# Identity products into unread banks at more places of TensorE's program

### Which function is being tuned?

```python
x = x + _L0_attn_a_ref(_layernorm(x), ...)   # causal attention, 16 heads of 8, rotary
x = x + _L0_ffn_ref(_layernorm(x), ...)      # 8 experts, 2 chosen for each token
x = x + _L0_attn_b_ref(_layernorm(x), ...)   # spectral mixing by FFT, gates, then an MLP
x = x + _L0_ffn_ref(_layernorm(x), ...)      # the experts again
```

```python
logits = jnp.einsum('btd,ed->bte', x, Wr)
probs = jax.nn.softmax(logits / TEMPERATURE, axis=-1)
topk_vals, topk_idx = jax.lax.top_k(probs, TOPK)
...
h = jax.nn.silu(jnp.einsum('btd,efd->btef', x, W1))
y = jnp.einsum('btef,edf->bted', h, W2)
out = jnp.einsum('bte,bted->btd', gate, y)
```

### Which lines change?

`unread(bank, n)` issues n products of the 128x128 float32 identity with itself repeated to 512 columns. The change calls it at nine places in the two programs of TensorE, copies the helper into the second block, and splits two loops so that a call can stand ahead of tile 17. The banks are ones that nobody reads at the time; no result depends on the products.

```diff
--- before.py
+++ after.py
@@ -943,6 +943,8 @@
             def expert(i):
                 experts.tensor(pe, i, i % 4)
 
+            pe.wait_ge(s_ar, NA * UNITS)
+            unread(0, 11)
             for t in range(TPB):
                 pv(UNITS - 1, t)
             router.ranks(pe, 2)
@@ -967,7 +969,12 @@
             router.totals(pe, 2)
             expert(10)
             expert(11)
-            over_slot_tiles(pe, lambda i, u: experts.tensor(pe, i, u), begin=12)
+            for i in range(12, FIRST[2]):
+                expert(i)
+            pe.wait_ge(s_tc, 6 * B)
+            unread(4, 5)
+            over_slot_tiles(pe, lambda i, u: experts.tensor(pe, i, u), begin=FIRST[2])
+            unread(4, 20)
 
         @block.vector
         def _(dve):
@@ -2165,6 +2172,13 @@
 
         @block.tensor
         def _(pe):
+            def unread(bank, n):
+
+                for _ in range(n):
+                    pe.matmul(ps[:, bank, :].rearrange("p (k n) -> p k n", n=P), c["ident"][:, :], bc(c["ident"][:, :], TPB, 1),
+                              start=True, stop=True)
+
+            unread(7, 5)
             pe.wait_ge(weights_loaded, 16 * (len(w) - 1))
             def transposed(b):
                 pe.wait_ge(s_xh, TPB * (b + 1))
@@ -2365,19 +2379,26 @@
             out(3)
             router.ranks(pe, 1)
             pe.wait_ge(s_tc2, B)
+            unread(5, 3)
             router.totals(pe, 0)
             router.transposes(pe, 2)
             router.logits(pe, 2)
+            unread(5, 3)
             router.transposes(pe, 3)
+            unread(5, 3)
             router.ranks(pe, 2)
             router.totals(pe, 1)
             router.logits(pe, 3)
             pe.wait_ge(s_x, B)
+            unread(5, 11)
             expert(0)
             router.ranks(pe, 3)
             expert(1)
             router.totals(pe, 2)
-            over_slot_tiles(pe, lambda i, u: experts.tensor(pe, i, u), begin=2)
+            for i in range(2, FIRST[2]):
+                expert(i)
+            unread(2, 2)
+            over_slot_tiles(pe, lambda i, u: experts.tensor(pe, i, u), begin=FIRST[2])
 
 
 def constants():
```

### Where does the old version spend its time?

One profiled execution on the slowest core, in us unless ns is written; L12 is line 12 of the kernel. 1 busy time (PEld: TensorE's weight loads), 2 busy tenths in 40 slices (PEclk: granted clock), 3 DMA queues, 4 the chain that ended last, 5 costly groups with the idle time before them and its releaser, 6 DMA issues. The chain is left out here.

```text
span 607.9 us, 12219 instructions
## 1 busy us (share of the span) xinstructions
PE 501.3 (82%) x3527; PEld 348.4 (57%) x3528; DVE 385.8 (63%) x1296; ACT 234.9 (39%) x480; POOL 318.0 (52%) x368
## 2 busy tenths in 40 slices
PE   2998999999989956978995589899979745969990
PEld 1444554545545425967994344644547634969990
DVE  3787978887797836752447539641684687424464
ACT  1232676767666832432442133101032222424440
POOL 1347258943266566485555664057150475785552
PEclk9999999999999978997999589899989956999996
DMA  7067122224222113444445000000000012332254
GB/s 197 21 196 227 41 61 95 80 76 141 84 71 67 42 48 100 117 120 105 114 127 158 11 0 0 1 1 1 0 1 0 19 44 71 86 93 75 70 158 114
DMA packets 46520, 46.11 MB, mean 76 GB/s; under 512 B 8661, under 2 KB 39952, under 8 KB 46320
## 3 DMA queue, kind: packets, MB, share of 16 engines
q1 hardware_dynamic: 36384, 30.70, 18.7%
q0 software_dynamic: 4544, 9.35, 4.5%
q10 hardware_dynamic: 5536, 5.38, 2.9%
HBM read 31.68 MB, written 15.12 MB: 77 GB/s over the span
## 5 line engine op out<-in xcount | busy, mean ns | idle before, releaser
L1265 ACT ACTIVATE store<-ps 128x512 f32<-128x512 f32 x160 | 90.3, 596 | 40.7 <-PE ps L817 40.3
L1037 DVE TENSOR_REDUCE at_mx<-ps 128x1 f32<-128x512 f32 (+1 forms) x128 | 72.8, 616 | 13.9 <-PE ps L804 13.5
L475 POOL DMA_INDIRECT expert_rows<-r_rows,r_sloti x64 | 62.9, 983 | 30.5 <-issue 16.3
L802 PE MATMUL ps<-at_hats 72*128 72x512 bf16 (+3 forms) x256 | 67.7, 302 | 5.0 <-DVE at_mx L1037 3.3
L1351 POOL TENSOR_SCALAR_AFFINE_SELECT store<-store 128x512 f32<-128x512 f32 x64 | 38.8, 633 | 45.1 <-ACT store L1265 45.0
L817 PE MATMUL ps<-at_hats 74*128 74x512 bf16 (+3 forms) x256 | 60.3, 299 | 1.5 <-DMA at_hats<-at_mT 1.2
L611 POOL DMA_INDIRECT expert_results<-at_vall x39 | 39.5, 1012 | 36.6 <-DVE at_vall L553 21.6
L611 POOL DMA_INDIRECT expert_results<-store x39 | 39.1, 1002 | 31.8 <-DVE store L553 21.2
L834 PE MATMUL ps<-store,at_vext 128*32 128x128 f32 (+3 forms) x512 | 48.5, 456 | 5.6 <-POOL store L1351 5.6
L804 PE MATMUL ps<-c_mask_q_bf,c_ident_bf 128*128 128x128 bf16 x256 | 49.8, 220 | 0.0
L585 PE MATMUL ps<-at_vall,at_hats 128*128 128x128 f32 x312 | 44.1, 287 | 3.9 <-issue 2.0
(11 more groups left out here) (310 smaller groups left out, 1033.0 us busy)
## 6 DMA issues: line engine op xcount, KB each, us to landing
at_hats<-parts SPq DMA_DIRECT2D x48, 96.0 KB
at_hats<-parts SPq DMA_DIRECT2D x16, 288.0 KB
moe_w<-moe_w_dram SPq DMA_DIRECT2D x8, 512.0 KB, 4.5
store<-ssm_tables_dram SPq DMA_DIRECT2D x35, 86.0 KB
at_vall<-expert_rows SPq DMA_DIRECT2D x39, 64.5 KB
store<-expert_rows SPq DMA_DIRECT2D x39, 64.5 KB
at_hats<-expert_results SPq DMA_DIRECT2D x8, 256.0 KB, 4.0
sm_gates<-expert_results SPq DMA_DIRECT2D x8, 256.0 KB, 3.6
```

The source lines that it names most:

```text
L475: pool.indirect_dma_start(self.xs_dram[:, :], bass.IndirectOffsetOnAxis(self.sloti[:, n, k:k + 1], 0), self.rows[:, k, n, :], None).then_i ...
L802: pe.matmul(bankA(n)[:, col:col + (t + 1) * P], hatq[0:MROW, slot, h, t * P:(t + 1) * P], hatk[0:MROW, slot, h, 0:(t + 1) * P], start=True ...
L1037: m = dve.tensor_reduce(mx[:, u % 2, t, h:h + 1], bankA(n)[:, 0:(t + 1) * P], AX.X, ALU.max)
L1265: act.activation(pt[:, u % 2, j // 2, S * (j % 2):S * (j % 2 + 1)], bankB(n), ACT.Exp).then_inc(s_e, 1)
```

### How long did it take before?

| | |
|---|---|
| time, median of three (lowest to highest) | 606.55 us (605.21 to 611.51) |
| the profiled execution: its time, its span | 609.65 us, 607.9 us |
| mean granted TensorE clock | 0.933 |
| busy share of PE, DVE, POOL, ACT | 82%, 63%, 52%, 39% |
| clock, PE busy in 220 to 222 us (behind attention) | 0.50, 0.00 us |
| clock, PE busy in 280 to 282 us (tile 17, first layer) | 0.53, 1.33 us |
| clock, PE busy in 344 to 346 us (start of phase two) | 0.50, 2.00 us |
| clock, PE busy in 490 to 492 us (second routing) | 0.50, 1.49 us |
| clock, PE busy in 546 to 548 us (tile 17, second layer) | 0.59, 1.08 us |

### What happened to the run time?

The kernel now needs 1.4% more time.

The change made the kernel slower. Over ten timed runs it took 617.63 us (median, 615.47 to 625.12) against 610.65 us for the kernel before on the same chips; the ratio is 1.0145, with a 95% interval of 1.0105 to 1.0185, so about +8.8 us (0.0145 x 610). The ratio compares fast executions alone and so is not that of the two medians, which stand 7.0 us apart. I had forecast 609.7 us and a range that ended at 614, from a start of 606.55 us; on that start the ratio gives 615.3 us, outside the range too.

What follows compares the result with a forecast made beforehand. TensorE was taken to bound the kernel through attention and the long runs of expert tiles. Phase one 0, between the phases +4.2, second routing +0.3, second tile 17 -1.4: +3.1 us, 609.7 us, range 603.5 to 614.

Steps and rivals of the forecast that it cites:

- The price of one product: Each added identity product was put at 0.86 us; eleven at 9.4 us, twenty at 17.1 us, five at 4.3 us.
- The barrier: Between the phases: twenty products hold TensorE until 343.8 us, so the barrier opens 6.4 us later.
- the first transposes: Start of phase two: five more products behind the barrier put them at 349.5 instead of 340.1 us, 9.4 us later.
- What the higher clock returns in phase two: After the barrier: full clock halves the half-speed products until 355 us and returns 5.2 us, leaving net +4.2 us.
- The second routing: Eleven products ahead of the second layer's first expert: 2.4 us late, 2.1 us given back, +0.3 us.
- Phase one: Calls behind attention and ahead of the first tile 17: delays and clock gains sum to about zero.
- the second tile 17: Phase two, filler ahead of tile 17: gives 1.4 us back.
- the attention products: Last products behind attention in phase one: start 3.9 us later behind eleven added products, run about 1 us shorter.
- the fourth group's transposes: Phase one, routing after attention: half-speed products around 234 us give back 1.7 us, so the fourth group slips by 1.3 us.
- the remaining calls: Calls other than those around the barrier and the eleven: zero for phase one, -1.4 us for the second tile 17.

Runs made afterwards that it cites:

- the pair: Only the twenty products at the end of phase one and the five at the start of phase two, against the kernel before: ratio 1.0121, 616.87 us.

### Why was the prediction wrong?

The main cause of the loss is the call of twenty products at the end of phase one. TensorE used to be done 12.07 us before the barrier between the phases opened; the twenty last 17.33 us, TensorE becomes the last to arrive, and all engines start phase two 6.61 us later. With these twenty alone the kernel took 615.08 us against 608.90, ratio 1.0105 (1.0068 to 1.0143), which is +6.4 us; with ten in the same place the ratio was 1.0010 (0.9968 to 1.0052) and the barrier opened as before; and with the five products behind the barrier left out and the counts of four calls cut (6 for 11 behind attention, 3 for 5 ahead of tile 17, 10 for 20 at the barrier, 7 for 11 in the second routing) the kernel was faster than before, 0.9910 (0.9867 to 0.9953). So the length of the call at the barrier costs, and filling the rests does not. That the 6.4 us are the hold of 6.61 us is inferred from the two sizes; a hold of that length without products was not run, and the traces leave it open. The executions that were traced with the twenty alone, and with the twenty and the five behind the barrier, were 4.80 and 4.30 us late at the last expert product, ahead of the call; from there to the first routing logits of the second layer they gained 0.16 and lost 2.92 us.

Step by step:

- The price of one product, 0.86 us from two records of 0.43 us, was right at full clock: eleven took 9.61 us and twenty 17.33 us. The Trainium skill, page "TensorE: Matmul & The Clock Gate", section "Wait — 56ns, not 53.3ns?", states a start-to-start time of 215.7 ns for 512 columns at the higher clock. The records here, of float32, stand 0.43 us apart, twice that figure; the trace agrees if one such record is two passes, which no run here shows.
- The barrier, forecast 6.4 us later, opened 6.61 us later; the first transposes, forecast 9.4 us later, came 9.72 us later (23.05 against 13.33 us after the last expert product). Right.
- What the higher clock returns in phase two, forecast as 5.2 us, is the step that failed, as far as the timed runs tell. I had read the half-speed rows of one trace as a fixed debt that a warm start pays off. The twenty alone cost 6.4 us of the 6.61 us by which they held the barrier, so 0.2 us came back (-2.1 to 2.5 us by the interval). The twenty and the five behind the barrier cost 7.4 us of 9.7, so 2.3 us came back (-1.4 to 6.0, which does not exclude 5.2). Single traces did show a shorter phase two, 123.19 and 126.27 us from the barrier to the second layer's first logits instead of 129.96, but two kernels that did not hold the barrier reached 124.26 and 126.65 us too, the latter in an execution that was slow as a whole, 626.14 us. So the falls of the clock in phase two are not owed to its first products alone, and with the twenty alone the clock was down again within 5 us of their end. Executions of one kernel differ: twelve timed runs with the twenty alone had mean granted clocks from 0.932 to 0.950. What decides on the falls is open. Each kernel left one trace, and the two short ones without a hold both had added products behind attention, the three of 129.90 to 129.99 us had none and show the same two falls.
- The Trainium skill, same page, section "What's actually happening", says that the warm-up is run-variable, as the monitor's window is free-running and does not reset when a kernel starts. That twelve runs of one kernel differ in their mean clock, and that the kernel before has low stretches near 353 and 384 us of phase two while the kernel with four calls shortened has none there, is in line with it.
- The second routing, forecast at +0.3 us net, was mis-sized. I took its eleven products at 9.4 us and full clock. In the trace they took 12.50 us, because the clock had fallen to 0.50 just before they began, although the short calls ahead of them kept TensorE over three quarters busy. Alone, these eleven took 12.16 us, put the second layer's first expert 5.7 us later, and cost 0.49% (0.11% to 0.87%), about 3 us.
- Phase one was forecast at zero, and no run has its calls alone. Everything but the twenty and the five around the barrier, the costly eleven of the second routing included, gave 0.9969 (0.9921 to 1.0017). Divided by the 1.0049 of those eleven alone this leaves 0.992 for all the other calls together, about -4.9 us, an estimate with some 0.6% to either side, where zero for phase one and -1.4 us for the second tile 17 were forecast. So these calls gained more than I had. In the trace the attention products, 3.9 us late by forecast, started 3.8 us late (7.76 us less the 3.97 us that the trace was late already), and the fourth group's transposes, 1.3 us late by forecast, came 1.1 us late (5.05 less 3.97 us). The clock then fell to 0.66 between 250 and 260 us, where the kernel before has 1.00, and the last expert product ended 3.3 us later (7.25 less 3.97 us). I had no term for a new fall of the clock further on; but the trace with the twenty alone, which has no call so early, lost 2.1 us over the same stretch, so part of this can be chance.
- The second tile 17, forecast to give 1.4 us back, had its clock gain, 1.3 us: it started 15.12 us late and the tile behind it 13.79 us late. But its rows landed late by as much, since the last output products before it were 13.69 us late, and nothing was left of the gain in this trace.

The direction was forecast rightly; the size, 3.1 us, was about a third of the 8.8 us. The mis-sized terms are the give-back behind the barrier (5.2 us forecast; 0.2 us with the twenty alone, 2.3 us with the pair), the eleven (0.3 us forecast, about 3 us) and, to the other side, the remaining calls (-1.4 us forecast, about -4.9 us). These parts add up to 5.5 us; the other 3.3 us have no place, within the width of the intervals.

### What carries over to other kernels?

Work that only keeps a clock up must end before the thing its engine would have waited for: measure the rest, divide by the product's length at the clock it will have then, not at full clock, and stay below. Ahead of a barrier the rest is as long as the slowest other engine needs, and what goes beyond it holds all engines at once, here by 6.61 us. Do not book the half-speed rows of a single trace as gain: take away or shorten one call and time it.

### What did the runs show of the hardware?

- The granted clock fell with only short rests: in the second routing of the trace of the change TensorE was busy 3.20, 3.45 and 3.05 us in three stretches of 4 us, with no rest above 1.17 us in the 20 us before, and the clock went 1.00, 1.00, 0.67 and then 0.50.
- The length of a rest alone did not decide. In the trace of the change the clock fell after a rest of 2.78 us ahead of the fourth group's transposes and was 0.66 from 250 to 260 us; with the twenty alone the rest at the same place was 2.77 us and the clock stayed at 1.00, as it did in the kernel before with 2.61 us. Both traces with eleven products behind attention have this fall, none of the six others has.
- Ten products did not carry the clock over the 4.75 us of rest that followed them: the next four transposes took 1.09 us instead of 0.60.
- A higher mean clock is no measure of time. The whole change had 0.967 and 1.0145 times the time of before; with four calls shortened and the five behind the barrier left out the clock was 0.964 and the ratio 0.9910.
